# Layer 1 in 19 full steps and a half step, layer 0 in six and a half, h copied from PSUM by ScalarE, sums for four units at once

### Which function is being tuned?

```python
# e: 2048 x 39 x 16, one embedding row of each of 39 tables per sample
z0   = einsum('bid,bjd->bdij', e, e)            # 39*39 products, for each of 16 d
cur0 = relu(einsum('bdk,kl->bld', z0, W0))      # 128 rows
h, direct0 = split(cur0, 2, axis=1)             # 64 and 64 rows
z1   = einsum('bid,bjd->bdij', e, h)            # 39*64 products
cur1 = relu(einsum('bdk,kl->bld', z1, W1))      # 128 rows
feat = sum over d of concat([direct0, cur1])    # 192 features
x = relu(concat([feat, dense_ctx]) @ W_top1 + b_top1)
x = relu(x @ W_top2 + b_top2)
y = x @ W_top3
```

### What was edited?

Layer 0 takes six full steps of 128 rows and one of 512 columns, in which each half of the partitions holds the products of one half of the columns. Layer 1 takes 19 full steps and one such half step; an x_lay tile now holds four x (32 rows each) and is used by two steps, so there are ten lays of a unit instead of five. h no longer goes to DRAM: ScalarE writes it from PSUM into h_pair, h_half and two h_quad tiles, by 12 instructions, and the direct half into r0 by a thirteenth. Nine steps of a unit are split, with three buffers instead of two. base, x_ring and x_more are single-buffered. The sum over d of layer 0 runs for four units at once.

```diff
-PRODUCTS0 = ((0, 0), (1, 0), (0, 1), (1, 1), (0, 2), (1, 2), (0, 3))
-STEPS0 = len(PRODUCTS0)
+PRODUCTS0 = ((0, 0), (1, 0), (0, 1), (1, 1), (0, 2), (1, 2))
+STEPS0 = len(PRODUCTS0) + 1
-SPLIT0 = (0, 3, 6)
-SPLIT1 = (1, 3, 6, 10, 11, 16, 17)
+SPLIT0 = (1, 4)
+SPLIT1 = (3, 4, 8, 9, 10, 13, 14)
-AFTER = (0, 1, 2, 3, 4, 5, 6)
+AFTER = (0, 2, 4, 6, 8, 10, 12)
-NS = 2
-NX = 4
+NS = 3
+NX = 6
...
-            def load_hlay(u, k):
...
+            def load_base(u, c):
+                if u >= 1:
+                    sp.wait_ge(z_made, at0(u - 1, 4 + c) + 1)
+                first = SH * TURNED[c]
+                src = x_rows[u, first:first + ROWS0:SH, :].unsqueeze(1).to_broadcast([F, SH, C])
+                sp.dma_start(base[c][0:ROWS0, :], src).then_inc(base_loaded[c], 16)
+                sp.dma_start(base[c][ROWS0:P, :], x_rows[u, EXTRA[c]:EXTRA[c] + P - ROWS0, :]).then_inc(base_loaded[c], 16)
...
+                    first = SH * 4 * (m - 1)
+                    src = x_rows[u, first:first + 3 * SH + 1:SH, :].unsqueeze(1).to_broadcast([4, QUAD, C])
+                sp.dma_start(lay(u, m), src).then_inc(lay_loaded[n % NX], 16)
...
+            def half_product(ps, place, w, last):
+
+                pe.wait_ge(z_made, place + 1)
+                for n in range(2):
+                    rows = slice(n * HROWS, (n + 1) * HROWS)
+                    mm = nc.tensor.matmul(ps[:, n * BANK:(n + 1) * BANK], w[rows, :],
+                                          z[WHOLE_NO[place] % NZ][rows, 0:BANK], start=False, stop=last)
                 mm.then_inc(z_used, 1)
...
             def relu0(u):
                 act.wait_ge(z_used, at0(u, STEPS0 - 1) + 1)
+                h = half(psA, u)
+                if u >= 1:
+                    act.wait_ge(z_made, at1(u - 1, 1) + 1)
+                for n in range(2):
+                    op = nc.scalar.activation(h_pair[n * H:(n + 1) * H, :], h[0:H, :], ACT.Relu)
+                op.then_inc(h_pair_made, 1)
+                for n in range(2):
+                    op = nc.scalar.activation(h_half[n * H:(n + 1) * H, :], h[0:H, n * BANK:(n + 1) * BANK], ACT.Relu)
+                op.then_inc(h_half_made, 1)
                 if u >= 2:
-                    act.wait_ge(h_stored[u % 2], 16 * (u // 2))
-                    act.wait_ge(sum0_done, u // 2)
-                nc.scalar.activation(half(r0, u), half(psA, u), ACT.Relu).then_inc(relu0_done, 1)
-                act.wait_ge(relu0_done, u + 1)
-                act.dma_start(h_rows[u, :, :], half(r0, u)[0:H, :]).then_inc(h_stored[u % 2], 16)
+                    act.wait_ge(z_made, at1(u - 2, STEPS1 - 1) + 1)
+                for k in range(2):
+                    for n in range(4):
+                        op = nc.scalar.activation(h_quad[u % 2][k][n * QUAD:(n + 1) * QUAD, :],
+                                                  h[k * QUAD:(k + 1) * QUAD, :], ACT.Relu)
+                    op.then_inc(h_quad_made[k], 1)
+                if u >= 4:
+                    act.wait_ge(sum0_done, u // 4 * 2)
+                rows = slice(0, H) if u % 4 >= 2 else slice(H, P)
+                nc.scalar.activation(half(r0, u)[rows, :], h[H:P, :], ACT.Relu).then_inc(relu0_done, 1)
...
-                    if s == 11 and u + 1 < UNITS:
-                        relu0(u + 1)
+                if u + 1 < UNITS:
+                    relu0(u + 1)
...
+            def sum0(q):
+                dve.wait_ge(relu0_done, 4 * q + 4)
+                sum_over_d(r0, 3 * q + 1)
+                add_last(r0, slice(H, P), feat_d, 2 * q, sum0_done)
+                add_last(r0, slice(0, H), feat_d, 2 * q + 1, sum0_done)
...
-                    if s == 8 and u % 2 == 0 and u >= 2:
+                    if s == STEPS1 - 2 and u % 2 == 0 and u >= 2:
                         sum1(u // 2 - 1)
-                    if s == 8 and u % 2 == 1:
-                        sum0(u // 2)
+                    if s == STEPS1 - 2 and u % 4 == 3:
+                        sum0(u // 4)
```

More of the change, by code:

```diff
@@ L20 @@
 ROWS0 = SH * F
-PRODUCTS0 = ((0, 0), (1, 0), (0, 1), (1, 1), (0, 2), (1, 2), (0, 3))
-STEPS0 = len(PRODUCTS0)
[L23 to L27, removed]
+PRODUCTS0 = ((0, 0), (1, 0), (0, 1), (1, 1), (0, 2), (1, 2))
+STEPS0 = len(PRODUCTS0) + 1
+TURNED = (0, 17)
+EXTRA = (63, 72)
+HALF_A = ((11, 49), (29, 15))
+HALF_B = ((29, 10), (1, 39), (8, 15))
+HROWS = P // 2
+WRAP = 6
+RING = SH * 59 + 1
+FQ = 9
+STEPS1 = 2 + 2 * FQ
+LAYS = 1 + FQ
 STEPS = STEPS0 + STEPS1
-SPLIT0 = (0, 3, 6)
-SPLIT1 = (1, 3, 6, 10, 11, 16, 17)
+SPLIT0 = (1, 4)
+SPLIT1 = (3, 4, 8, 9, 10, 13, 14)
 WHOLE0 = tuple(s for s in range(STEPS0) if s not in SPLIT0)
 WHOLE1 = tuple(s for s in range(STEPS1) if s not in SPLIT1)
-AFTER = (0, 1, 2, 3, 4, 5, 6)
+ORDER0 = SPLIT0 + WHOLE0
+AFTER = (0, 2, 4, 6, 8, 10, 12)
 NZ = 4
-NS = 2
-NR = 4
-NX = 4
-NH = 8
+NS = 3
+NX = 6
 M1, M2 = 512, 256
@@ L42 @@
 DENSE = 16
+QUAD = P // 4
 FP = mybir.dt.float32
@@ L82, in tower @@
         x_rows = nc.dram_tensor("x_rows", [UNITS, RING, C], FP, kind="Internal").ap()
-        h_rows = nc.dram_tensor("h_rows", [UNITS, H, C], FP, kind="Internal").ap()
         ident = sb("ident", [P, P])
         ids_all = sb("ids_all", [P, TILES, F], U32)
[L87 to L94, removed]
+        emb = [sb(f"emb{n}", [P, (F + WRAP) * D]) for n in range(2)]
+        emb_spread = sb("emb_spread", [P, DH, SH * (P // SH + 1)])
+        bases = sb("bases", [P, 2 * C])
+        x_ring = sb("x_ring", [P, C])
+        x_more = sb("x_more", [P, 2 * C])
+        half_a = sb("half_a", [P, BANK])
+        half_b = sb("half_b", [P, BANK])
+        x_lay = sb("x_lay", [P, NX * C])
+        x_last = sb("x_last", [P, BANK])
+        h_quad = [[sb(f"h_quad{n}_{k}", [P, C]) for k in range(2)] for n in range(2)]
+        h_pair = sb("h_pair", [P, C])
+        h_half = sb("h_half", [P, BANK])
         z = [sb(f"z{n}", [P, C]) for n in range(NZ)]
@@ L100, in tower @@
         r1 = sb("r1", [P, 2 * C])
[L101 to L103 removed]
+        w0 = sb("w0", [P, STEPS0, L])
+        w0_hi = sb("w0_hi", [P, len(SPLIT0), L], FR)
+        w0_lo = sb("w0_lo", [P, len(SPLIT0), L], FR)
         w1 = sb("w1", [P, len(WHOLE1), L])
@@ L112, in half, with lay @@
             return t[:, (u % 2) * C:(u % 2 + 1) * C]
[L114 to L120, removed]
-        w1_raw = r1[:, 0:len(SPLIT1) * L].rearrange("p (s l) -> p s l", s=len(SPLIT1))
[L123 to L128, removed]
+        base = [bases[:, c * C:(c + 1) * C] for c in range(2)]
+        more = [x_ring[:, :], x_more[:, 0:C], x_more[:, C:2 * C]]
+        def lay(u, m):
+            n = (LAYS * u + m) % NX
+            return x_lay[:, n * C:(n + 1) * C]
+        w0_raw_a = r0[:, 0:STEPS0 * L].rearrange("p (s l) -> p s l", s=STEPS0)
+        w0_raw_b = r0[:, C:C + STEPS0 * L].rearrange("p (s l) -> p s l", s=STEPS0)
+        w1_raw = r1[:, 0:len(SPLIT1) * L].rearrange("p (s l) -> p s l", s=len(SPLIT1))
+        wt1c = bases[:, 0:M1]
+        wt1d = [bases[:, M1:2 * M1], x_ring[:, 0:M1]]
+        wt2 = bases[:, 2 * M1:2 * M1 + K1 * M2].rearrange("p (k n) -> p k n", k=K1)
+        hid1 = [t.rearrange("p (k c) -> p k c", k=K1) for t in (x_more[:, :], x_lay[:, 0:2 * C])]
+        hid2 = [x_lay[:, n * C:(n + 1) * C].rearrange("p (k c) -> p k c", k=K2) for n in (2, 3)]
+        y_row = x_lay[0:1, 4 * C:6 * C]
         b1 = small[:, 0:K1]
@@ L153, in tower @@
         x_kept = sem("x_kept")
[L154 to L157, removed]
+        x_stored = sem("x_stored")
+        base_loaded = [sem(f"base{n}_loaded") for n in range(2)]
+        more_loaded = [sem(f"more{n}_loaded") for n in range(1, 3)]
+        half_a_loaded = sem("half_a_loaded")
+        half_b_loaded = sem("half_b_loaded")
         lay_loaded = [sem(f"lay_loaded{n}") for n in range(NX)]
-        hlay_loaded = [sem(f"hlay_loaded{n}") for n in range(NH)]
+        last_loaded = sem("last_loaded")
+        h_pair_made = sem("h_pair_made")
+        h_half_made = sem("h_half_made")
+        h_quad_made = [sem(f"h_quad_made{n}") for n in range(2)]
         z_made = sem("z_made")
@@ L182, in _ @@
         def _(sp):
[L183 to L190, removed]
@@ L192, in load_more @@
-            def load_more(u, t):
[L193 to L201, removed]
-                if n >= NX:
[L203 to L206, removed]
@@ new lines, in load_more, with load_halves @@
+            def load_more(u, t):
+                if u >= 1:
+                    sp.wait_ge(z_made, at0(u - 1, 2 * t + 1) + 1)
+                sp.dma_start(more[t], x_rows[u, 3 * SH * t:3 * SH * t + P, :]).then_inc(more_loaded[t - 1], 16)
+            def load_halves(u):
+                if u >= 1:
+                    sp.wait_ge(z_made, at0(u - 1, STEPS0 - 1) + 1)
+                for dst, loaded, runs in ((half_a, half_a_loaded, HALF_A), (half_b, half_b_loaded, HALF_B)):
+                    p = 0
+                    for f, rows in runs:
+                        src = x_rows[u, SH * f:SH * (f + rows - 1) + 1:SH, :]
```

(247 more changed lines are left out.)

51 lines of the change are left out of this document (21 added, 30 removed).

### Where does the old version spend its time?

One profiled execution on the slowest core, in us unless ns is written; L12 is line 12 of the kernel. 1 busy time (PEld: TensorE's weight loads), 2 busy tenths in 40 slices (PEclk: granted clock), 3 DMA queues, 4 the chain that ended last, 5 costly groups with the idle time before them and its releaser, 6 DMA issues.

```text
span 1614.7 us, 13509 instructions
## 1 busy us (share of the span) xinstructions
PE 1500.2 (93%) x4496; PEld 823.9 (51%) x4496; DVE 1447.6 (90%) x1315; ACT 482.7 (30%) x495; POOL 978.8 (61%) x628
## 2 busy tenths in 40 slices
PE   0278999999999999999999999999999999999999
PEld 0244555555555555555555555555555555555533
DVE  0267999999999999999999999999999999999920
ACT  0123233232333233232333232333333332322222
POOL 6788888888685858678585858587685830000000
PEclk9889999999999999999999999999999999999999
DMA  3567766667667776667667676677767676664500
GB/s 82 142 164 198 199 190 177 182 182 197 186 175 189 197 192 176 182 181 198 181 176 194 189 201 173 182 186 188 190 176 192 181 206 169 184 183 105 137 1 0
DMA packets 93980, 273.75 MB, mean 170 GB/s; under 512 B 18635, under 2 KB 28747, under 8 KB 93717
## 3 DMA queue, kind: packets, MB, share of 16 engines
q1 hardware_dynamic: 64822, 236.15, 54.7%
q10 hardware_dynamic: 9120, 31.59, 5.7%
q0 software_dynamic: 19968, 5.15, 2.8%
HBM read 241.22 MB, written 31.60 MB: 169 GB/s over the span
## 4 chain that ended last, share of the span: by engine, by line
PE 64%; DVE 22%; issue 10%; POOL 2%; DMA 1%; ACT 1%; DVEq 0%; ACTq 0%
PE psB L297 31%; PE psA L297 9%; DVE z L510 8%; DVE z_split L510 7%; PE psB L313 5%; DVE z_lo L518 4%; PE psB L306 4%; PE psB L309 4%; DVE r L554 3%; POOL emb L277 2%; PE psB L377 2%; PE psA L306 2%; PE psA L289 2%; PE psA L313 2%; PE psA L309 2%
## 5 line engine op out<-in xcount | busy, mean ns | idle before, releaser
L277 POOL DMA_INDIRECT emb<-in_tbl,ids_all x624 | 978.6, 1568 | 329.8 <-issue 186.8
L297 PE MATMUL psB<-z,w 128*128 128x512 f32 x1664 | 748.0, 593 | 10.1 <-DVE z L510 10.0
L437 ACT ACTIVATE z_hi<-z_split 128x1024 fp32r<-128x1024 f32 (+1 forms) x320 | 338.5, 1058 | 1013.5 <-DVE z_split L510 1001.3
L510 DVE TENSOR_TENSOR z<-h_lay,x_lay 128x1024 f32<-128x1024 f32 x416 | 499.0, 1218 | 11.4 <-DMA h_lay<-h_rows 10.9
L297 PEld LDWEIGHTS psB<-z,w 128*128 128x128 f32 x1664 | 313.1, 190 | 344.4 <-issue 302.1
L518 DVE TENSOR_TENSOR z_lo<-z_split,z_hi 128x1024 fp32r<-128x1024 f32 (+1 forms) x320 | 391.9, 1225 | 1.1 <-ACT z_hi L437 1.1
L510 DVE TENSOR_TENSOR z_split<-h_lay,x_lay 128x1024 f32<-128x1024 f32 x224 | 266.8, 1214 | 0.8 <-DMA h_lay<-h_rows 0.8
L297 PE MATMUL psA<-z,w 117*128 117x512 f32 x512 | 241.2, 593 | 0.0
L306 PE MATMUL psB<-z_hi,w_hi 128*128 128x512 f32 x448 | 183.1, 490 | 0.6 <-ACT z_hi L437 0.5
L313 PE MATMUL psB<-z_lo,w_hi 128*128 128x512 f32 x448 | 145.7, 406 | 21.4 <-DVE z_lo L518 19.4
L297 PEld LDWEIGHTS psA<-z,w 117*128 117x128 f32 x512 | 97.3, 190 | 110.4 <-issue 101.3
(11 more groups left out here) (39 smaller groups left out, 590.2 us busy)
## 6 DMA issues: line engine op xcount, KB each, us to landing
x_lay<-x_rows SPq DMA_DIRECT2D x160, 512.0 KB, 7.2
h_lay<-h_rows SPq DMA_DIRECT2D x128, 512.0 KB, 7.5
x_more<-x_rows SPq DMA_DIRECT2D x96, 512.0 KB, 7.2
x_rows<-x_ring ACTq DMA_DIRECT2D x32, 468.0 KB
base_a<-x_rows SPq DMA_DIRECT2D x32, 468.0 KB
base_b<-x_rows SPq DMA_DIRECT2D x32, 468.0 KB
emb<-in_tbl,ids_all POOLq DMA_INDIRECT x624
h_rows<-r ACTq DMA_DIRECT2D x32, 256.0 KB, 4.6
```

The lines of the kernel that those rows point to most:

```text
L277: nc.gpsimd.indirect_dma_start(emb[t % 2][:, f * D:(f + 1) * D], None, tables[f], bass.IndirectOffsetOnAxis(ids_all[:, t, f:f + 1], 0)).th ...
L297: mm = nc.tensor.matmul(ps[:, cs], w, z[WHOLE_NO[place] % NZ][0:k, cs], start=first, stop=last)
L437: nc.scalar.activation(z_hi[n % NS][0:k, :], z_split[n % NS][0:k, :], ACT.Copy).then_inc(z_hi_made, 1)
L510: nc.vector.tensor_tensor(out[0:k, :], a[0:k, :], b[0:k, :], ALU.mult).then_inc(z_made, 1)
```

### How long did it take before?

| | us |
|---|---|
| median of 3 runs (1617.08 to 1619.9) | 1619.32 |
| the profiled execution's own time | 1616.55 |
| its span | 1614.7 |
| TensorE busy | 1500.2 (93%) |
| VectorE busy | 1447.6 (90%) |
| ScalarE busy | 482.7 (30%) |

### What happened to the run time?

The changed kernel takes 2605.6 us (median of 8 runs, 2602.15 to 2610.53); the kernel before, 1618.64 (8 runs). The ratio is 1.61, with a 95% interval of 1.6081 to 1.6119. The profiled execution spans 2599.0 us.

What follows compares the result with a forecast made beforehand. It took VectorE as the bound before (45.2 us a unit) and TensorE after (about 44.3): some 28 us over 31 units plus 8 at the start, 1619 less 36, gives 1583 us, range 1555 to 1614.

Steps and rivals of the forecast that it cites:

- So TensorE becomes the bound: Steady units: TensorE would need 43.7 to 44.6 us against VectorE's 42.4, so a unit falls to about 44.3 us.
- The sum: Whole kernel: 0.9 x 31, some 28 us, from shorter units plus 8 us at the start; 1619 less 36.
- The way to slower that it named: Each unit's start: ScalarE's copies or single-buffered loads starve VectorE, giving 46.6 us a unit, about 1655 us; slower had chance 0.12.
- VectorE's 42.4 us a unit: VectorE in a unit: some 2.8 us less from fewer steps, one subtraction and half a sum, from 45.2 to about 42.4.
- The fall of a unit from 45.2 to 44.3 us: Steady units: a unit bound by VectorE at 45.2 us becomes one bound by TensorE at about 44.3, 0.9 less.
- the half product: TensorE, half steps: costs as much as a full product's 1.72 us, or some 0.4 less if its row halves overlap in part.
- the prediction's 1.3 for transposes: TensorE in a unit: transposes take about 1.3 us beside the plain and split products.
- 8 for the start alone: Kernel start: the first wait for h through DRAM, 10.9 us, becomes two ScalarE copies of about 1.0 each; 8 us taken.

### Why was the prediction wrong?

The prediction was 1583 us, 1555 to 1614, faster with a chance of 0.80. The change took 2605.6 us, 1.61 times the time before (interval 1.6081 to 1.6119).

**The main cause.** The changed kernel fills each tile of x from four source rows repeated 32 times (two rows repeated 64 times for the first tile of a unit and the half tile), and such a transfer puts only four (or two) of the 16 DMA engines to work. In the trace, stretches of tile loads run at about 102 GB/s with 0.2 to 0.3 of the engines' time, or at 52 GB/s with 0.1, beside others at 220 to 297. Nine tiles of 512 KB at 102 GB/s are 46 us, the first tile and the half tile at 52 GB/s another 15: 61 us of a unit that takes 76.5, where before a unit took 45.3. A unit moves 9.18 MB; the other 3.7 MB, if spread evenly over the sixteen engines at the same 26 GB/s for each, add some 9 us to the busiest ones, which makes an estimate of 70. With the same bytes of the same rows asked for one row at a time (its 32 or 64 copies outermost), and nothing else changed, the kernel took 1552.47 us. With only the two-row tiles so treated it took 2273.53; with the four-row tiles moved on two engines instead of four, 4013.58. The counts of packets under 512 B in these traces, read as one for each engine of a transfer, fit 4, 2 and 16 engines for the three kinds of transfer, and no other three numbers. The Trainium skill's page "DMA: Bandwidth & Descriptors", section "Why a DMA increments its semaphore by 16 and not by 1", says that a transfer uses the largest number of engines, up to 16, that divides the size of the slowest dimension of both of its sides. By that rule, a slowest dimension of 4 or 2 in the source against 128 partitions gives 4 or 2 engines, and one of 32 or 64 on both sides gives 16; the runs agree.

**The step that failed** is "So TensorE becomes the bound", with a unit of about 44.3 us. The transfers became the bound instead, and a unit took 76.5. The sum had terms for VectorE, TensorE and ScalarE, and none for the transfers. Their bytes indeed hardly change (273.75 to 293.91 MB), and before the change transfers had 1% of the chain, with the DMA engines busy 0.70 of the time. Bytes and busy share do not show how many engines one transfer can use, and the change altered that: the sources before ran over 16 in their outermost dimension (39 for the bases), the new ones over 4 and 2. This could be read in the code.

**The way to slower that it named**, ScalarE's copies or single-buffered loads starving VectorE at each unit's start, by 2 us a unit, was not it. VectorE did starve, before the first product of layer 1 alone 7.8 us a unit, but not for that reason. The 13 copies and the single buffers are all still there in the kernel of 1552.47 us, where from 600 to 1000 us TensorE is busy 400.00 of 400 us and VectorE 392.01. The loads of layer 0's x tiles (bases), single-buffered, do appear with 16% in the slow kernel's chain, but behind the other tiles in a queue that was backed up: one issue took 9.76 us, and 0.87 with the tiles asked for one row at a time.

**The rest of the sum, tested where the transfers are out of the way.** With the tiles asked for one row at a time, TensorE is the bound, as the sum had it, and VectorE's 42.4 us a unit held: 392.01 of 400 us are 42.4 of 43.3. The fall of a unit from 45.2 to 44.3 us was forecast too small: it takes 43.3. The term that was mis-sized is the half product, two matmuls on 64 rows each, which was put at 0 to 0.4 us less than a full one's 1.72. The timeline of TensorE in that kernel (start us, us) shows a full product of 1.72 and a half product of 1.06, so 0.66 less; the 37 half products from 600 to 1400 us all take 1.06:

```profile
906.53 1.88 PE L342 MATMUL psA<-z,w 128*128 128x512 f32 x4
908.25 3.60 PE L342 MATMUL psB<-z,w 128*128 128x512 f32 x8
911.77 1.13 PE L350 MATMUL psA<-z,w 64*128 64x512 f32 x4
912.83 0.73 PE L360 MATMUL psB<-z_hi,w_hi 128*128 128x512 f32 x2
```

Sixteen full products at 1.72, two halves at 1.06, nine split ones at 1.37 and the prediction's 1.3 for transposes make 43.3, the measured unit. That it fits so well is in part luck: taken from start to start over 600 to 1400 us, the terms are 1.69, 1.06, 1.49 and 0.8, and the differences cancel. The Trainium skill's page "TensorEngine Tiling (Array Packing)", section "Tiling Modes", says that different tiles of the array can run their matmuls in parallel. The trace agrees in part for the two halves of 64 rows: 1.06 us, where no overlap would be 1.72 and full overlap 0.86. Of the gain of this kernel, 1619.39 less 1552.47 = 66.9 us, the shorter units give 31 x 2.0 = 62; the 5 left are for start and end together, where the prediction took 8 for the start alone. So for a kernel whose tile loads use all the engines the prediction had the right bound and direction, but not the size: it gave a gain of 36 us, about half of 66.9, and 1552.47 lies below its range of 1555 to 1614.

### What carries over to other kernels?

When a change alters the shape of a transfer, look at its outermost dimension on both sides as well as at its bytes: tiles from four repeated rows moved at 102 GB/s, and with four transfers of one repeated row for each tile the whole stream, all other loads with it, moved at 210. A transfer chain with DMA engines at a low busy share is the sign; the GB/s row over one unit then shows plateaus (52, 102) that name the number of engines (two and four, at some 26 GB/s each). Give the queues a term in the sum, in us for each unit, even where their share before was harmless.

### What did the runs show of the hardware beyond that?

Transfers that use few engines did not share out the sixteen among themselves. With each four-row tile filled by two two-row transfers, issued one after the other, the stretches of tile loads stayed at 52 GB/s. The queue did not simply finish one transfer before it began the next: a load of another 512 KB tile (x_more, from 128 rows) leaves 16 counts in the trace as it lands, which I read as one for each engine. In that run, 14 of them came within 2 us of the first and the last two more than 6.5 us after it, in 31 of 32 units. With only the two-row tiles asked for one row at a time, so that four-row tiles were left, 12 came together and the other four after a gap of more than 0.9 us, in 29 of 32. So the tile loads stood on the same two, or the same four, engines, and other loads waited for those alone.

In the changed kernel, where TensorE waits for data, its clock falls too. The mean granted clock from 600 to 1000 us is 0.88, and 1.00 with the tiles asked for one row at a time. The timeline of the changed kernel around a wait and windows before and after the wait (the granted clock is the third figure from the end):

```profile
1054.21 0.62 PE L362 MATMUL psB<-z_hi,w_hi 128*128 128x512 f32 x2
1054.67 0.63 PE L365 MATMUL psB<-z_hi,w_lo 128*128 128x512 f32 x2
...
1071.40 1.22 PE L369 MATMUL psB<-z_lo,w_hi 128*128 128x512 f32 x2 [5.15 <-DVE z_lo L592]
1072.42 1.05 PE L362 MATMUL psB<-z_hi,w_hi 128*128 128x512 f32 x2
1073.27 1.05 PE L365 MATMUL psB<-z_hi,w_lo 128*128 128x512 f32 x2
```

```profile
1050.00:1055.00 5.00, 4.22 (x16) 2.77 (x16) 5.00 (x6) 2.42 (x4) 0.00 (x0) 1.00 0.15 54
1071.40:1075.00 3.60, 3.60 (x9) 2.83 (x10) 3.15 (x3) 3.53 (x5) 0.00 (x0) 0.50 0.14 55
```

After 5.15 us of idle time a pair follows the last after 0.85 us (1072.42 to 1073.27) instead of 0.46 (1054.21 to 1054.67): about half the rate, at a granted clock of 0.50 instead of 1.00, the lower of the two levels of 1.2 and 2.4 GHz. The wait comes first and the lower clock after it: with the tiles asked for one row at a time the waits and the low clock are both gone.
